# Last head pair: the second expert layers moved ahead of the values product, the output product and the second batch's projections

## The diff under test

The table of the last pair is put in another order, and the GELUs of experts 5 and 6 move from step 9 to step 6. The set of operations is the same. `pv (1, 1)` goes from step 3 to step 9, `out (1, 1)` from step 9 to step 10; the last two `down` go from step 11 to step 9.

```diff
 FINAL = {
-    1: [("tok", 5), ("q", 1, 0), ("rsum", 1, 1)], 3: [("tok", 6), ("pv", 1, 1), ("hidT", 0)], 4: [("up", 5)],
-    5: [("hidT", 1)], 6: [("down", 0), ("q", 1, 1), ("k", 1, 0)], 7: [("down", 1), ("hidT", 2), ("hidT", 3)],
-    8: [("down", 2), ("hidT", 4)], 9: [("out", 1, 1), ("down", 3), ("up", 6)],
-    10: [("down", 4), ("hidT", 5), ("hidT", 6)], 11: [("down", 5), ("down", 6), ("k", 1, 1)], 12: [("v", 1, 0)],
+    1: [("tok", 5), ("rsum", 1, 1), ("tok", 6)], 3: [("hidT", 0), ("up", 5)],
+    4: [("down", 0), ("hidT", 1), ("up", 6)], 5: [("down", 1), ("hidT", 2)], 6: [("down", 2), ("hidT", 3), ("hidT", 4)],
+    7: [("down", 3), ("down", 4)], 8: [("hidT", 5), ("hidT", 6)],
+    9: [("down", 5), ("down", 6), ("pv", 1, 1), ("q", 1, 0)], 10: [("q", 1, 1), ("k", 1, 0), ("out", 1, 1)],
+    11: [("k", 1, 1)], 12: [("v", 1, 0)],
     14: [("rsum", 0, 0)], 15: [("pv", 0, 0)], 19: [("rsum", 0, 1)], 21: [("v", 1, 1)], 23: [("pv", 0, 1)],
     25: [("out", 0, 0)], 27: [("rsum", 1, 0)], 30: [("pv", 1, 0)], 31: [("out", 1, 0), ("out", 0, 1)],
 }
...
-GELUS = {"mid": {2: range(MID_FFN)}, "last": {2: range(MID_FFN), 9: (5, 6)}}
+GELUS = {"mid": {2: range(MID_FFN)}, "last": {2: range(MID_FFN), 6: (5, 6)}}
```

## The program it belongs to

```python
def reference(x, W_Q, W_K, W_V, W_O, gate_w, gate_b, w1, b1, w2, b2):   # x: 2 x 1024 x 128
    xn = layernorm(x)
    # causal attention, 16 heads of 64
    q, k, v = (einsum('ahe,bce->bach', W, xn) for W in (W_Q, W_K, W_V))
    attn = softmax(where(causal, einsum('bach,baCh->bacC', k, q), -1e10) / 8)
    s = einsum('aeh,bach->bce', W_O, einsum('bacC,baCh->bach', attn, v))
    # 64 experts of 128 -> 512 -> 128, three for each of 2048 tokens, at most 64 rows each
    fe, fg = top_k(xn @ gate_w + gate_b, 3); fg = softmax(fg)
    buf = zeros(64, 64, 128).at[fe, pos].set(xn[tok], mode='drop')
    y = gelu(buf @ w1 + b1) @ w2 + b2
    g = silu(sum over the three of fg * y[fe, pos])
    return x + s * g
```

## The kernel as it stood

| what | value |
|---|---|
| time, median of 3 runs (lowest to highest) | 684.41 us (684.33 to 684.69) |
| the profiled execution's own time; its span | 685.96 us; 684.1 us |
| PE busy | 630.0 us (92%) |
| DVE; ACT; POOL busy | 442.8 us (65%); 436.3 us (64%); 100.4 us (15%) |
| mean granted TensorE clock | 0.982 |
| gathers of the results (POOL, L551) | 48 of about 1.0 us busy, first at 611.6 us, last at 673.6 us |

### Its profile

One profiled execution on the slowest core, in us unless ns is written; L12 is line 12 of the kernel. 1 busy time (PEld: TensorE's weight loads), 2 busy tenths in 40 slices (PEclk: granted clock), 3 DMA queues, 4 the chain that ended last, 5 costly groups with the idle time before them and its releaser, 6 DMA issues.

```text
span 684.1 us, 15188 instructions
## 1 busy us (share of the span) xinstructions
PE 630.0 (92%) x4888; PEld 407.2 (60%) x4888; DVE 442.8 (65%) x834; ACT 436.3 (64%) x1032; POOL 100.4 (15%) x113
## 2 busy tenths in 40 slices
PE   4588999799999999999999999999999999998970
PEld 1555565465666666775667656775667656675540
DVE  7689474665747575665846665675846657366773
ACT  3465655664686658775687648865587656876540
POOL 2001777300000000000000000000000000017773
PEclk9989999999999999999999999999999999999995
DMA  3605941231814576057723477056732466226122
GB/s 97 210 2 128 317 104 40 52 105 54 221 39 103 162 194 183 7 138 214 204 80 90 143 190 213 4 142 182 194 123 59 138 195 184 76 74 166 51 63 76
DMA packets 66068, 85.82 MB, mean 125 GB/s; under 512 B 10280, under 2 KB 31164, under 8 KB 66032
## 3 DMA queue, kind: packets, MB, share of 16 engines
q1 hardware_dynamic: 62960, 80.84, 42.4%
q0 software_dynamic: 3072, 4.52, 2.4%
HBM read 53.54 MB, written 8.39 MB: 91 GB/s over the span
## 4 chain that ended last, share of the span: by engine, by line
PE 73%; DVE 9%; POOL 6%; issue 5%; ACT 3%; DMA 1%; SPq 1%; POOLq 0%; DVEq 0%; ACTq 0%
PE ps_m L682 16%; PE ps_t L633 15%; PE ps_s L618 8%; PE ps_s L619 7%; PE ps_m L701 5%; PE ps_m L714 5%; PE ps_m L575 5%; POOL w_sb L551 4%; PE ps_m L690 3%; PE ps_m L707 3%; DVE row_min L1047 3%; PE ps_m L579 2%; POOL b_sb L551 2%; PE ps_m L661 2%; PE ps_s L621 2%
## 5 line engine op out<-in xcount | busy, mean ns | idle before, releaser
L787 ACT ACTIVATE probs<-ps_s,row_min 128x128 f32<-128x128 f32 (+7 forms) x256 | 190.2, 743 | 206.9 <-DVE row_min L1047 203.3
L1047 DVE TENSOR_REDUCE row_min<-ps_s 128x1 f32<-128x128 f32 (+7 forms) x256 | 191.0, 753 | 59.0 <-PE ps_s L621 55.6
L633 PE MATMUL ps_t<-ident,probs 128*128 128x128 f32 x1152 | 177.6, 277 | 10.6 <-DVE probsT L1062 5.9
L633 PEld LDWEIGHTS ps_t<-ident,probs 128*128 128x128 f32 x1152 | 123.7, 141 | 34.8 <-ACT probsT L806 10.2
L618 PE MATMUL ps_s<-q_hl,k_hh 128*128 128x512 f16 (+3 forms) x384 | 126.8, 330 | 13.6 <-ACT probs L787 9.7
L682 PE MATMUL ps_m<-probsT,v_sb 128*64 128x512 f32 (+3 forms) x768 | 130.9, 490 | 0.3 <-ACT probsT L806 0.3
L619 PE MATMUL ps_s<-q_hl,k_ll 128*128 128x512 f16 (+3 forms) x384 | 120.7, 328 | 0.0
L806 ACT ACTIVATE probsT<-ps_t 128x128 f32<-128x128 f32 (+3 forms) x256 | 111.1, 434 | 2.6 <-PE ps_t L633 1.8
L551 POOL DMA_INDIRECT w_sb<-results_dram,from_slot x36 | 36.5, 1014 | 495.0 <-DMA results_dram<-y_sb 484.4
L682 PEld LDWEIGHTS ps_m<-probsT,v_sb 128*64 128x64 f32 x768 | 52.7, 137 | 77.7 <-issue 68.7
L1062 DVE COPY probsT<-ps_t 128x512 f32<-128x512 f32 x128 | 87.3, 682 | 6.2 <-PE ps_t L633 6.2
(11 more groups left out here) (94 smaller groups left out, 585.9 us busy)
## 6 DMA issues: line engine op xcount, KB each, us to landing
w_sb<-w_in SPq DMA_DIRECT2D x32, 512.0 KB, 3.6
w_sb<-w_in SPq DMA_DIRECT2D x64, 256.0 KB
q_hl<-parts SPq DMA_DIRECT2D x64, 128.0 KB
k_hh<-parts SPq DMA_DIRECT2D x64, 128.0 KB
k_ll<-parts SPq DMA_DIRECT2D x64, 128.0 KB
b_sb<-b_in SPq DMA_DIRECT2D x64, 128.0 KB, 3.6
slots_dram<-w_sb SPq DMA_DIRECT2D x4, 512.0 KB, 4.1
b_sb<-b_in SPq DMA_DIRECT2D x64, 32.0 KB
```

The source lines that it names most:

```text
L633: last = pe.transpose(ps_t[n % 2][:, P * (j % GRP):P * (j % GRP) + P], probs[:, t % SLOTS, P * j:P * j + P], ident[:, :])
L787: act.activation(probs[:, t % SLOTS, 0:n], ps_s[t % 2][:, 0:n], ACT.Exp, bias=row_min[:, t % 4:t % 4 + 1], scale=-1.0, accum_out=row_sum[: ...
L1047: dve.tensor_reduce(row_min[:, t % 4:t % 4 + 1], ps_s[t % 2][:, 0:P * (i + 1)], AX_X, ALU.min).then_inc(min_ready, 1)
```

## Forecast, written ahead of the run

The start of the gathers, which need every y stored, was taken to bound the kernel. Terms of +4.0, +1.7, +0.8 and +1.9 us summed to +8.4 us; 692.0 us was forecast, range 687.5 to 695.0 us.

## On the chip

Change in run time: +2.0%.

The changed kernel takes 697.95 us (median of four runs, 697.15 to 699.56) against 684.38 us before on the same chip: 13.6 us slower, a ratio of 1.020 with a 95% interval of 1.0179 to 1.0221. The profiled execution has a span of 696.8 us. TensorE's busy time hardly moved, 633.2 us for 630.0 us. Source lines stand one lower than before: L683 is `pv`, L691 `out`, L708 `hidT`, L715 `down`, L873 the GELU, L504 the store of y, L552 the gather. L362 is the load of the output weights, L698 `tok`, L702 `up`, L849 the copy of `hidT`, L923 VectorE's reading of a projection, L1101 that of the output product, L1019 the start of the sum of the gathered rows.

A forecast was written before the change was run, and what follows sets the result against it.

The forecast's parts named there:

- the gathers' start sets the end: At the end, GpSimd's 48 gathers need every y stored; VectorE idles 6.98 us, so the time moves with their start.
- the second layers gain nothing by standing earlier: SyncE stores y 2 to 6 only after the output product at step 10's end; only 1.26 us of work drops out.
- the values product had covered the GELUs: Before, the values product covered ScalarE's five GELUs, 582.04 to 584.75, and what follows until the first hidT copy ends.
- The sum of 8.4 us: Slowdown summed from four terms: +4.0 us, about +1.7 us, about +0.8 us and about +1.9 us.
- end of the first second layer: On TensorE, put at 587.65 us, 3.4 us earlier than the 591.08 of before.
- +7.4 work, +1.7, +0.8: Up to the output product: 7.4 us more work, 1.7 us for GELUs of experts 5 and 6, 0.8 us bank wait.
- from there to the first gather: Five stores and the output weights' load go in one burst where one store was left: about +1.9 us.
- The product's wait for its PSUM bank: In step 10, the output product waits for its bank behind three projections: about +0.8 us.
- The term for the GELUs of experts 5 and 6: These GELUs stand right ahead of the copies that the next second layers need: about +1.7 us.
- the added work of 7.4 us: More TensorE work than before between the first second layer and the output product: 7.4 us.
- The way to a faster kernel that the prediction named: ScalarE runs far enough ahead that TensorE never waits; 1.26 us and idle time outweigh the 1.9 us burst: 683.7 us.
- idle time of 1.3 us around 579 us: TensorE's idling before the change, claimed to vanish in the faster case: 1.3 us.

## Looking back

### Why the prediction had the right side and too small a size

The main cause: the change makes TensorE late, by waits that the old order covered, and SyncE's queue hands that delay to the gathers, because it stores the second layers' results y 2 to 6 only after the output product (1, 1), which now comes last. From the last pair's first expert product to the last product that the stores need, TensorE takes 42.64 us for 31.47 us; it waits 9.7 us there in all, for 0.3 us before. The first gather starts 13.4 us later by the same count, and the kernel is 13.6 us slower. With SyncE storing y 2 to 6 ahead of its wait for the output product, and nothing else changed, the kernel took 689.92 us; with the values product (1, 1) alone put back to step 3 it took 692.05 us, and with both 683.76 us, against 685.14 us before on that chip.

- **That the gathers' start sets the end.** Right. VectorE's wait for the last quarter is 6.97 us after and 6.98 us before. With the stores ahead of the wait for the output product the gathers began 14 us earlier, and only then did another chain, TensorE's last output product, set the end.
- **That the second layers gain nothing by standing earlier, as the queue waits for the output product.** Right. In the changed kernel TensorE is done with them at 605.47 us, but the first gather starts at 623.73 us. Storing without that wait was worth 8.8 us (from +13.6 to +4.8 us).
- **That the values product had covered the GELUs.** Right, and worth 6.7 us as measured with that product put back (from +13.6 to +6.9 us).
- **The size.** Wrong: 8.4 us were forecast and 13.6 us measured, and the time lies outside the range of 687.5 to 695.0 us. The sum of 8.4 us would also have given 692.8 us, where 692.0 us was forecast. The three parts of the sum, from the two traces:

| part | forecast | measured |
|---|---|---|
| end of the first second layer, from the pair's first expert product | 3.4 us earlier | 11.91 for 13.79 us: 1.9 us earlier |
| from there to TensorE's last product that the stores need | +7.4 work, +1.7, +0.8: 9.9 us more | 30.73 for 17.68 us: 13.1 us more |
| from there to the first gather | +1.9 us | 5.11 for 2.87 us: +2.2 us |

Two steps failed. The first is the date of the first second layer: the forecast let ScalarE end its first `hidT` copy 0.7 us earlier than before, as TensorE would have little to do from step 2 on. Counted from the pair's first expert product it ended 0.7 us later (10.72 for 10.00 us). The change also moves the token transpose of expert 6 from step 3 to step 1, where TensorE waited 1.62 us for that expert's loads; this wait stood in the sum at nothing. The scores behind it came later, and so did the exponential ahead of the GELUs, 3.44 us after the pair's first expert product for 2.71 us before. From the end of the GELUs to the end of the copy ScalarE then took 2.53 us, and 2.54 us before. The 1.62 us are about the missing 1.5 us of the first row. No run took this wait away, so its share is read from the traces alone.

The second is the way to the output product, where one term was too small and two were missing. The product's wait for its PSUM bank was put at 0.8 us and took 2.19 us: the product shares its bank with the projection before last, which ScalarE and VectorE must both read first, and ScalarE reached it only behind an exponential. Behind that wait the granted clock was 0.59 in the next 4.0 us, mostly the lower of its two levels, 1.2 GHz, and the output product took 2.08 for 1.06 us; the forecast had every matmul at its length of before. And a wait of 0.93 us for the `hidT` copy of expert 5 was missed. With the output product put ahead of two of those projections, its wait and the slow clock were gone and the kernel took 692.85 us, 5.7 us less than the change relative to before. The term for the GELUs of experts 5 and 6 (1.7 us) was right: TensorE waited 1.59 us. So was the added work of 7.4 us: without these three waits and the 1.02 us of the slow product 7.3 us are left of the second row's 13.1 us.

The clock also fell behind the wait of 2.81 us for the GELUs: it was 0.55 in the next 3.8 us, and `hidT`, `up` and the scores took about 1.4 us longer. These cost nothing at this place, as ScalarE was busy without a break until the end of its copy and TensorE still waited 0.62 us for it. The Trainium skill ("TensorE: Matmul & The Clock Gate", Part 1: The HAM clock gate) says that the gate knows two rates, half and full, set by how busy TensorE has lately been. The trace agrees: behind the two gaps lengths go up by a factor of up to two (2.08 for 1.06 us) and fall back.

The way to a faster kernel that the prediction named did not occur: TensorE waited for ScalarE. It also counted on idle time of 1.3 us around 579 us, where the trace of before shows TensorE idle for 0.3 us.

### What to carry to other kernels

Moving a result earlier on the compute engine is worth nothing until the queue that sends it on lets it pass: read what else stands ahead of it in that queue. A long product that seems to be in the way may be what covers another engine's work, so ask which wait shows when it is gone. Look at everything that an edit moves: here a small transpose came to stand ahead of its loads. Matmuls behind a new gap may run at the lower clock; that costs time only where other engines wait for them. Where uses alternate between two buffers, what sits two places ahead prices a use as much as its own inputs do.

### What was not expected of the hardware

Gaps of TensorE of 2.81 and 2.19 us were each followed by stretches of some 4 us at a mean granted clock of 0.55 and 0.59, while after gaps of 1.62 and 1.59 us in the same trace the matmuls kept nearly their usual lengths. The slow matmuls were about 2.4 us longer in all, of which only the output product's 1.0 us lay on the way to the stores.

The same gap of 2.19 us stands ahead of the output product in four kernels, but the product behind it took 2.08 us in the changed kernel, 1.77 us with the stores ahead of the wait for it, 1.51 us with the values product put back as well, and 1.16 us with the values product alone put back. So the length of the gap alone does not tell which matmuls behind it are slow.

VectorE hands a delay of the gathers back to TensorE. In the changed kernel the third quarter's sum waits 2.83 us for gathers in front of the last values product's reader in VectorE's order, and the last output product on TensorE idles 3.19 us. Before, these were 2.36 and 2.73 us; with the stores ahead of the wait for the output product TensorE idles 0.90 us.
